# Sharing the exchange transfers of an attention kernel between SyncE and GpSimd

### What is the reference?

```python
def attn(q, k, v):                       # 16 heads of 32
    qh, kh, vh = heads(q @ Wq.T + bq), heads(k @ Wk.T + bk), heads(v @ Wv.T + bv)
    scores = einsum('bhqd,bhkd->bhqk', qh, kh) / sqrt(32)
    scores = where(tril(ones((S, S))), scores, -inf)
    return merge(einsum('bhqk,bhkd->bhqd', softmax(scores), vh)) @ Wo.T + bo

def ffn(x):                              # 512 -> 128 -> 2048 -> 128 -> 512
    return gelu(x @ U1 @ V1 + b1) @ U2 @ V2 + b2

x = x + attn(layernorm(x), ctx, ctx)
x = x + ffn(layernorm(x))
```

### What was edited?

Of each unit's sixteen transfers the last four (unit 0) or five (unit 1) in the same order are issued by GpSimd, the others by SyncE as before. GpSimd's are counted on semaphores of their own, and TensorE and VectorE wait for both. In GpSimd's program the exchange of unit 0 comes ahead of the residual's accumulating DMA; that of unit 1 follows the subtraction `attn_lo`, except in group 1, where it goes ahead of it.

```diff
+        exchanged_pool = [sem(f"exchanged_pool{u}") for u in range(2)]
...
-        EXCHANGES = 16 * Q * Q
+
+        PAIRS = [(i, (i + d) % Q) for d in range(Q) for i in (0, 2, 1, 3)]
+        BY_POOL = (4, 5)
...
+        def turned_block(u, i, j):
+
+            return halfway[u][i * (P // Q):(i + 1) * (P // Q), j, :, :, :].rearrange("p h k c -> p (h k c)")
+
+        def arrived(u, i, j):
+
+            return turned[u][j * (P // Q):(j + 1) * (P // Q), i, :, :, :].rearrange("p h k c -> p (h k c)")
+
+        def exchange_ready(eng, grp, u):
+
+            eng.wait_ge(blocked, (2 * grp + u + 1) * HG)
+            if grp:
+                eng.wait_ge((weighed, av_done)[u], grp)
...
             def exchange(grp, u):
-
-                sp.wait_ge(blocked, (2 * grp + u + 1) * HG)
-                if grp and u == 0:
-                    sp.wait_ge(weighed, grp)
-                if grp and u == 1:
-                    sp.wait_ge(av_done, grp)
-                w = P // Q
-                for d in range(Q):
-                    for i in (0, 2, 1, 3):
-                        j = (i + d) % Q
-                        sp.dma_start(turned[u][j * w:(j + 1) * w, i, :, :, :].rearrange("p h k c -> p (h k c)"),
-                                     halfway[u][i * w:(i + 1) * w, j, :, :, :].rearrange("p h k c -> p (h k c)")).then_inc(exchanged[u], 16)
+                exchange_ready(sp, grp, u)
+                for i, j in PAIRS[:-BY_POOL[u]]:
+                    sp.dma_start(arrived(u, i, j), turned_block(u, i, j)).then_inc(exchanged[u], 16)
...
+            def exchange(grp, u):
+                exchange_ready(pool, grp, u)
+                for i, j in PAIRS[-BY_POOL[u]:]:
+                    pool.dma_start(arrived(u, i, j), turned_block(u, i, j)).then_inc(exchanged_pool[u], 16)
+
...
                         rstds(b + 1)
+                    exchange(grp, 0)
                     if g == 3:
                         pool.wait_ge(xres_set, b * 16 + 16)
                         pool.dma_start(xres[:, :, :], x[bass.ds(b, 1), :, :].rearrange("a (t p) d -> p (a t) d", p=P),
                                        accum_op=ALU.add).then_inc(residual_ready, 16)
-                    if begun:
+                    if begun and g != 1:
                         attn_lo(grp - 1, (g - 1) % NG)
+                    exchange(grp, 1)
+                    if begun and g == 1:
+                        attn_lo(grp - 1, 0)
...
-                    dve.wait_ge(exchanged[u], grp * EXCHANGES)
+                    dve.wait_ge(exchanged[u], grp * 16 * (len(PAIRS) - BY_POOL[u]))
+                    dve.wait_ge(exchanged_pool[u], grp * 16 * BY_POOL[u])
...
-                    pe.wait_ge(exchanged[u], (grp + 1) * EXCHANGES)
+                    pe.wait_ge(exchanged[u], (grp + 1) * 16 * (len(PAIRS) - BY_POOL[u]))
+                    pe.wait_ge(exchanged_pool[u], (grp + 1) * 16 * BY_POOL[u])
```

### What does the profiler show before the change?

The page is one execution under the profiler, slowest core; times in us unless marked ns, Lnnn a source line. Parts: engine busy times, 40 slices in busy tenths (PEclk is TensorE's granted clock), DMA queues, the critical chain, the costliest instruction groups (busy, mean ns, idle before and its releaser), DMA issues. The chain is left out here.

```text
span 1115.4 us, 20404 instructions
## 1 busy us (share of the span) xinstructions
PE 950.7 (85%) x7205; PEld 722.9 (65%) x7205; DVE 693.9 (62%) x1880; ACT 645.1 (58%) x1683; POOL 107.4 (10%) x136
## 2 busy tenths in 40 slices
PE   5998789978978997897899789787628899999998
PEld 5776567656656765665576566655526677777776
DVE  4676567656647765664776566466633666666655
ACT  4667456645645764564566456554521767766675
POOL 1001110100111010011101001100010100000000
PEclk9999899988989998898999889998868999999999
DMA  8233554554475456446544644635573555655445
GB/s 264 63 100 73 146 157 111 126 140 122 110 141 158 116 115 152 118 113 147 151 113 116 148 122 110 147 92 159 111 149 104 131 133 131 130 126 135 95 90 145
DMA packets 95530, 142.43 MB, mean 128 GB/s; under 512 B 22466, under 2 KB 39362, under 8 KB 95300
## 3 DMA queue, kind: packets, MB, share of 16 engines
q1 hardware_dynamic: 86980, 124.35, 42.5%
q0 software_dynamic: 8448, 16.78, 9.2%
HBM read 65.55 MB, written 16.78 MB: 74 GB/s over the span
## 5 line engine op out<-in xcount | busy, mean ns | idle before, releaser
L711 DVE CUSTOM_DVE_ANT_0 score_ps<-score_ps,causal_add 128x128 f32<-128x128 f32 (+3 forms) x512 | 233.0, 522 | 90.8 <-PE score_ps L963 90.8
L574 ACT ACTIVATE probs_wide<-score_ps,shift 128x512 f32<-128x512 f32 (+1 forms) x256 | 159.8, 642 | 83.9 <-DVE shift L711 83.9
L984 PE MATMUL out_ps<-turned,vc 128*32 128x128 f32 x1792 | 74.9, 314 | 102.1 <-DMA turned<-halfway 102.0
L984 PEld LDWEIGHTS out_ps<-turned,vc 128*32 128x32 f32 x1792 | 55.9, 125 | 131.1 <-issue 89.1
L702 DVE STREAM_TRANSPOSE halfway<-probs_wide 128x512 f32<-128x512 f32 (+1 forms) x256 | 140.4, 604 | 0.3 <-ACT probs_wide L574 0.3
L1263 DVE TENSOR_TENSOR hT<-gelu,hT 128x512 fp32r<-128x512 f32 x128 | 87.9, 689 | 70.0 <-ACT hT L1250 69.8
L574 ACT ACTIVATE probs_last<-score_ps,shift 128x256 f32<-128x256 f32 (+1 forms) x256 | 104.1, 426 | 41.4 <-DVE shift L711 41.4
L1243 ACT ACTIVATE gelu<-psf,b1c 128x512 f32<-128x512 f32 x128 | 88.1, 688 | 49.0 <-PE psf L1384 45.2
L562 ACT ACTIVATE turned<-ring 128x512 f32<-128x512 f32 x64 | 35.8, 596 | 137.4 <-PE ring L970 137.3
L963 PE MATMUL score_ps<-k,q 32*128 32x512 f32 (+3 forms) x1024 | 96.1, 467 | 20.7 <-ACT probs_wide L574 13.2
L874 PE MATMUL ring<-xnT,wqT 128*128 128x512 f32 x384 | 107.3, 417 | 6.2 <-DVE xnT L688 6.2
(11 more groups left out here) (126 smaller groups left out, 1408.3 us busy)
## 6 DMA issues: line engine op xcount, KB each, us to landing
turned<-halfway SPq DMA_DIRECT2D x512, 64.0 KB, 2.0
turned<-halfway SPq DMA_DIRECT2D x512, 48.0 KB, 1.9
xbuf<-in_x_dram SPq DMA_DIRECT2D x8, 1024.0 KB, 5.7
vc<-in_ctx_dram SPq DMA_DIRECT2D x8, 1024.0 KB, 6.2
xres<-x_scratch SPq DMA_DIRECT2D x8, 1024.0 KB, 9.1
xres<-in_x_dram POOLq DMA_DIRECT2D x8, 1024.0 KB, 10.0
x_scratch<-xres SPq DMA_DIRECT2D x32, 256.0 KB, 2.4
vc<-x_scratch SPq DMA_DIRECT2D x32, 256.0 KB, 9.1
```

What stands on the lines that cost most here:

```text
L574: done = nc.scalar.activation(probs[u][:, h, c0:c1], score_ps[:, h, c0:c1], ACT.Exp, scale=-1.0, bias=shift[:, par, h, i:i + 1], accum_out ...
L711: done = nc.vector.tensor_tensor_reduce(out=score_ps[:, h, c0:c1], in0=score_ps[:, h, c0:c1], in1=causal_add[:, S - (c1 - c0):S], scale=1. ...
L984: done = nc.tensor.matmul(out.rearrange("p (i c) -> p i c", i=Q), values, turned[u][:, :, h, kt, :], start=(kt == 0), stop=(kt == qt))
```

### How long did it take before?

| what | value |
|---|---|
| median of the timed runs | 1112.46 us (1109.69 to 1117.66) |
| the profiled execution, its own time | 1117.22 us |
| its span in the trace | 1115.4 us |
| attention stage, about | 58 to 840 us of the span |
| PE busy (whole span) | 950.7 us, 85% |
| DVE, ACT, POOL busy | 62%, 58%, 10% |
| PE busy, granted clock, DMA share, 58 to 840 us | 643.44 us, 0.92, 0.52 |
| PE busy, granted clock, DMA share, 406.4 to 414.5 us | 8.10 us, 1.00, 0.96 |
| exchange transfers of 64 KB and 48 KB, issue to landing, median | 2.0 us and 1.9 us |
| residual accumulation of 1 MB, issued by GpSimd, issue to landing | 10.0 us |
| TensorE's wait for the exchange, longest | 18.5 us |

### What was expected?

TensorE sets the attention stage's end, with 102.0 us of exchange waits. Savings of 32, 27 and 10 us make 69 us less wait; next limits take back about half, 35 us, giving 1077 us, range 1045 to 1108.

### Did it help?

The kernel now needs 7.1% less time.

| | before | after |
|---|---|---|
| median | 1111.08 us (1109.24 to 1117.66) | 1032.30 us (1031.01 to 1035.81) |
| ratio, 95% interval | | 0.9286 (0.924 to 0.9333) |
| span in the trace | 1115.4 us | 1029.2 us |
| PE busy | 950.7 us | 922.8 us |
| granted clock, whole span | 0.942 | 0.978 |

What follows compares the result with a forecast made beforehand.

Steps and rivals of the forecast that it cites:

- The wait to be removed: TensorE's 102.0 us of waits for exchanged blocks in the attention stage: 69 us less, from 32, 27 and 10 us.
- The one in group 1: TensorE's 3.63 us wait before unit 1's products: SyncE's last transfer goes out near 449.4, so it vanishes, 27 us.
- the 21 us allowed for all others: TensorE's exchange waits besides the two that return in every batch: half of some 21 us goes, giving 10 us.
- How the wait after group 3 arises: Before unit 0's products: half issue, half bandwidth; twelve issues on SyncE end at 414.1, saving 4 of 6.47 us, 32 us.
- The next limits take back about half: TensorE's next limits, the ScalarE and VectorE chains and DMA load, take back about half of 69 us, 35 us.
- The clock: TensorE's clock behind the waits: the prediction gave it no term and no size.
- The way to a slower kernel: GpSimd's transfers land 10 us after issue, at 421.9 not 418.7: 77 us lost against about 50 won, 1139 us; slower 0.08.

### Why was the prediction wrong: the wait was sized right, the discount and the clock were not?

**Main cause.** TensorE's two recurring waits in the attention stage, in each batch one before unit 0's sums after group 3 and one before unit 1's in group 1, ended when SyncE had issued its last exchange transfer and that had landed. The change takes 9 of 32 issues a group off that list. TensorE's waits for the exchange fell from 102.0 to 35.7 us, and with them went most of the work at half clock behind them: TensorE's busy time fell by 27.9 us. Of these 94.2 us 8.0 came back, and the traced time fell by 86.2. With the moved transfers simply left out, and GpSimd issuing none, the kernel took 1007.0 us where the kernel before took 1111.7, so no second queue is needed for the gain. Nor are fewer bytes, since the changed kernel moves all of them and took 1032.3 us. What both kernels share is SyncE's shorter list. And with unit 0's four transfers alone moved, the wait before unit 1's sums shrank from 3.7 us in each of six batches to 2.7 us in all, though SyncE still issued all sixteen of unit 1's transfers.

**The wait to be removed: right.** I forecast 69 us less wait, and 66.3 were measured. In six batches the forecast of 7.4 us a batch for the two regular waits makes 44.4; 44.2 were measured. The one in group 1 vanished, as forecast (its 29 us had gone into the sum as 27). The split was less exact. The regular waits came in seven batches and not in eight, and the waits around the last batch were larger than the 21 us allowed for all others.

**How the wait after group 3 arises: right in kind, wrong in its times.** I multiplied 0.64 us by sixteen and had SyncE through unit 0's exchange at 416.7. The single issues of the trace before say otherwise. These are the twelfth to the sixteenth:

```profile
416.04 0.59 SPq L411 DMA_DIRECT2D turned<-halfway  x1
416.67 1.48 SPq L411 DMA_DIRECT2D turned<-halfway  x1
418.19 1.52 SPq L411 DMA_DIRECT2D turned<-halfway  x1
419.76 1.77 SPq L411 DMA_DIRECT2D turned<-halfway  x1
421.58 0.59 SPq L411 DMA_DIRECT2D turned<-halfway  x1
```

The 1 MB accumulation went out at 414.54, and the next issues took up to 1.77 us each. The last ended at 422.17, and 2.8 us later TensorE went on. The change takes just these last four away. After it, the twelve that stay took 11.1 us (377.94 to 389.02), not the 7.7 that I had, since the accumulation now comes early and stretches the middle ones. The wait left was 2.8 us on average where I had 2.5: two errors that offset each other, so the close agreement is in part luck.

**"The next limits take back about half": this step failed.** I took 34 of the 69 us off again. Measured were 66.3 us less wait and 27.9 us less busy time of TensorE, and the span is 86.2 us shorter, so only 8.0 came back, most of it as a new wait for VectorE's `xres`, 6.4 us in six times. I had named ScalarE, VectorE and the DMA load as next limits without a row that showed them near. The rows showed the opposite: in the stall VectorE and ScalarE stood still as well (2.70 and 0.00 us busy of 6.40), because their next work waited for TensorE (ScalarE goes on at 427.94 and VectorE at 430.80, both with what TensorE made after the stall). They shift with it and take little back. The rows are TensorE's last work, the stall and the work after it:

```profile
412.00:418.50 6.50, 6.46 (x32) 4.44 (x30) 2.53 (x16) 4.62 (x19) 2.71 (x2) 1.00 0.75 165
418.50:424.90 6.40, 0.00 (x0) 0.00 (x1) 2.70 (x8) 0.00 (x0) 0.00 (x0) 0.75 0.99 211
424.90:430.00 5.10, 5.07 (x47) 4.46 (x48) 0.00 (x0) 1.85 (x5) 0.00 (x0) 0.64 0.33 78
```

**The clock: left out of the sum, the second step that failed.** The forecast had put it at nothing. These same rows of the kernel before show it (the granted clock is the third number from the end). It is 1.00 up to the stall, and 0.64 in the 5 us of full work that follow, much of that at 1.2 GHz. With the shorter waits TensorE did its work in 27.9 us less. That this is the stall's doing was tested: with both recurring waits of the kernel before left in place, but with idle transposes in them, the kernel was 1.3% faster (1098.5 against 1111.7 us), and the sums after the wait took 1.08 instead of 1.93 us. In six batches TensorE's useful work then took 482.0 us, against 503.0 before and 482.3 after the change. The Trainium skill, in "TensorE: Matmul & The Clock Gate", section "HAM oscillation — how this bites in real kernels", describes such a kernel, in which every DMA wait is followed by work at half clock; the trace agrees for the recurring waits before the change, of 3.1 to 7.2 us, each of which has its sums at half clock behind it. The change did not end this. In the changed kernel the wait after group 3 shown above is 2.49 us, and the work behind it is at 0.64 as well:

```profile
389.70:392.20 2.50, 0.04 (x4) 0.07 (x6) 2.35 (x7) 0.00 (x0) 0.00 (x0) 1.00 0.63 173
392.20:397.00 4.80, 4.80 (x46) 4.19 (x47) 0.36 (x2) 1.79 (x5) 0.00 (x0) 0.64 0.35 82
```

In the changed kernel the mean granted clock over the first 1.9 us of these sums was 0.62 or less in five of seven batches, and 0.88 and 1.00 in the other two, so a part of the slow work stays. With the moved transfers left out altogether the waits for the exchange are at most 1.5 us in six batches, the granted clock is 1.00, and TensorE is busy for another 6.9 us less.

**Other explanations.** The 1 MB broadcast also goes out earlier in the changed kernel. That is not the cause: with it held back to its old place the changed kernel took 1026.5 us, and the kernel before with the broadcast moved ahead took 1109.4, with its wait now before the other unit's sums. Nor does each unit's share help only its own wait: with unit 0's four transfers alone on GpSimd the kernel took 1049.2 us, with unit 1's five alone 1066.2. The gains of 65 and 48 us overlap, since both shorten one list.

**The way to a slower kernel** was GpSimd's transfers landing as late as its 1 MB one, 10 us after their issue. It did not come: their median was 2.3 us, beside 2.4 for SyncE's of the same size. The page's rows of DMA issues after (KB each, us to landing):

```profile
turned<-halfway SPq DMA_DIRECT2D x384, 64.0 KB, 2.4
...
turned<-halfway POOLq DMA_DIRECT2D x128, 64.0 KB, 2.3
```

**Still open:** how the 25 us by which the kernel without the moved transfers is faster still divide between bytes and GpSimd's issuing. What they show is a slower landing and not a slower SyncE: its twelve issues took 11.5 us without them and 11.1 with them, and the last landed 2.0 and 3.7 us after its issue.

### What carries over to other kernels?

Add up the issues that one engine makes in a period, 0.64 us each here, and compare them with the time until the last is needed: a list of 32 small transfers made TensorE wait 102.0 us here though the DMA engines were 0.53 busy. Moving a few issues to an engine with time to spare was worth 66.3 of them, and, where TensorE's clock had been low behind the wait, the slow work as well. Take back a part of a sum only for a limit that a row shows to be near: here the other engines stood still in the stall too, and 8.0 of 94.2 us came back.

### What did the runs show of the hardware?

An issue on SyncE is not of fixed length. It took 0.59 us in the free case (0.64 from start to start), and up to 1.77 us in the single issues shown above, while a 1 MB transfer was under way and the DMA engines were 0.99 busy; 24 issues behind a broadcast took 0.93 us each. GpSimd's issue of a block of the same kind took 0.50 us in the row below and 0.52 in the mean of all 288, no more than SyncE's:

```profile
L523 POOL DMA_DIRECT2D turned<-halfway x9: 496/498/506, 313.1 to 321.4; - x9
```

These are minimum, median and maximum in ns, after.

The Trainium skill, in "DMA: Bandwidth & Descriptors", section "Issuing engines are not separate DMA queues", says that all issuing engines feed the same DMA engines and that a second one saves only "the time on the sequencer it takes to initiate the DMA, which is usually small relative to the DMA itself". The first half fits these runs: with a part of the transfers on a second queue the median landing of SyncE's own 64 KB ones rose from 2.0 to 2.4 us. The second does not hold for transfers of 64 KB here. One issue took 0.64 us beside 2.0 us to landing, but the landings overlap and the issues do not: sixteen issues took 10.2 us, and 2.0 us of landing followed.
